# Attention and local aggregation on one core: other orders, halves, a four-bank last feed-forward, and shifted transfers for two thirds of the transposed rows

### What is the reference?

```python
def _L1_conv_ref(x, ...):                       # x: 16 x 32 x 32 x 32, already group-normalised
    k = clip(_connection_counts(x), max 9)      # from |x - upsample(downsample(x))|, summed over channels
    patches = the 9 neighbours of each pixel, zero padded by 1
    sim = cosine similarity of the pixel with each neighbour, over the channels
    order = argsort(-sim); keep the k best neighbours of each pixel
    w = exp(sim_sorted) * sel;  w = w / (w.sum + 1e-8)
    enhanced = sum_j w_j * patch_j + group_norm(x) * gamma + beta
    return enhanced + (relu(enhanced @ w1.T + b1) @ w2.T + b2)

x = x + window_attention(_gn(x), Wq, bq, Wk, bk, Wv, bv, Bbias)   # 4 heads, windows of 16 pixels, softmax
x = x + _L1_conv_ref(_gn(x), gamma, beta, w1, b1, w2, b2)
```

### What was edited?

- Two thirds of `x2T` are no longer transposed. TensorE transposes only the windows of rows 0, 3, 6, ... 30 (11 transposes in 3 groups instead of 32 in 8), ScalarE copies them in 3 copies, and four transfers on the SyncE queue (`shift_windows`) copy from these the other 21 windows inside SBUF, shifted by 34 or 68 partitions, in pieces of 512 bytes. `aggregate` waits for these transfers. GpSimd clears the last window of `x2T` once.
- The first group's input comes in two halves on two queues, is normalised in two halves, and VectorE instead of ScalarE copies its v; the scales of groups 1 to 3 are worked out later. The masks' parameters come in 4 transfers instead of 8. TensorE runs 50 matmuls of no use to the result before its first projection.
- The last group: `wT` is put into two banks and copied by ScalarE and VectorE; the feed-forward's hidden values go into four banks instead of two; VectorE does one of each two relus, and the output half runs in three parts.
- The fixed orders of TensorE, ScalarE, VectorE and SyncE are changed throughout (only the last group's part is shown). Results are stored in halves. The final sums of group 2 move on VectorE from before the similarities of group 3 to both sides of its levels.

```diff
+        ps_wT2 = bank[4]
         ps_band = [[bank[6], bank[7]] * 2] * (G - 1) + [[bank[6], bank[7], bank[2], bank[3]]]
         ps_agg = [bank[6], bank[7]]
-        ps_hid = [bank[0], bank[1]]
+        ps_hid = [[[bank[0], bank[1]]] * 2] * (G - 1) + [[[bank[0], bank[1]], [bank[2], bank[3]]]]
         ps_ends = bank[5]
         ps_rank = bank[5][:, 0:K2 * W]
...
-            sp.dma_start(x_all[:, 0:T], images_of(x_d, 0)).then_inc(s_xin[0], 16)
+            sp.dma_start(x_all[:, 0:BANK], images_of(x_d, 0)[:, 0:BANK]).then_inc(s_xin[0], 16)
+            def by_image(d, i, lo, hi):
+
+                return d.rearrange("(h i c) n -> i h c n", h=HALVES, i=NI)[i, :, :, lo:hi]
+
...
+            def shift_windows(g):
+                sp.wait_ge(s_xTc, 3 * g + 3)
+                sp.wait_ge(s_up, UP * g + UP)
+                after(sp, s_f, g, 1, 0)
+                for first in range(1, 3):
+                    kept, n = REACH - first * PW, (H - first + 2) // 3
+                    sp.dma_start(xT_v[0:kept, first::3], xT_v[first * PW:REACH, 0:3 * n - 2:3]).then_inc(s_win, 16)
+                    n = (H - first + 2) // 3 - (first == 1)
+                    sp.dma_start(xT_v[kept:REACH, first:first + 3 * n - 2:3], xT_v[0:first * PW, 3:3 + 3 * n - 2:3]) \
+                      .then_inc(s_win, 16)
+
...
+            def store_result(g, n):
+                sp.wait_ge(s_fin, 2 * g + n + 1)
+                sp.dma_start(images_of(out_d, g)[:, n * BANK:(n + 1) * BANK], xg(g, n * BANK, BANK)).then_inc(s_out, 16)
...
+            load_k(0)
+            store_v(0)
+            second_k_half()
+            load_v(0)
+            load_k(1)
+            store_v(1)
+            load_v(1)
+            load_k(2)
+            store_v(2)
+            shift_windows(0)
+            load_v(2)
+            load_k(3)
+            shift_windows(1)
+            store_result(0, 0)
+            store_result(0, 1)
+            store_v(3)
+            load_v(3)
+            store_result(1, 0)
+            store_result(1, 1)
+            shift_windows(2)
+            store_result(2, 0)
+            shift_windows(3)
+            store_result(2, 1)
+            store_result(3, 0)
+            store_result(3, 1)
+            sp.wait_ge(s_out, 16 * 2 * G)
 
 
         @block.tensor
...
+            pe.wait_ge(s_init, 1)
+            for _ in range(WARM):
+                pe.matmul(ps_rank, rank0[:, 0:P], rank0[:, :], start=True, stop=True, skip_group_check=True)
...
-            def transpose_x2(g, lo, hi):
-
-                if lo == 0:
+            def transpose_x2(g, c):
+
+                if c == 0:
                     pe.wait_ge(s_x2, g + 1)
                     after(pe, s_fin, g, 2, 0)
-                for b in range(lo, hi):
-                    if b >= 2:
-                        pe.wait_ge(s_xTc, XB * g + b - 1)
-                    for r4 in range(4):
-                        at = (4 * b + r4) * PW
-                        ins = pe.transpose(ps_xT[b % 2][0:REACH, r4 * P:(r4 + 1) * P], x2p[:, at:at + REACH], ident)
-                    ins.then_inc(s_xT, 1)
+                if c == 2:
+                    pe.wait_ge(s_xTc, 3 * g + 1)
+                for k in range(4 * c, min(4 * c + 4, THIRDS)):
+                    at = 3 * k * PW
+                    ins = pe.transpose(ps_xT[c % 2][0:REACH, (k % 4) * P:(k % 4 + 1) * P], x2p[:, at:at + REACH], ident)
+                ins.then_inc(s_xT, 1)
 
             def transpose_weights(g):
                 pe.wait_ge(s_w, g + 1)
                 for b in range(XB // 2):
-                    ins = pe.transpose(ps_wT[0:WIDE, b * P:(b + 1) * P], wpair[:, b * P:b * P + WIDE], ident)
+                    to, at = (ps_wT2, b - 2) if g == G - 1 and b > 1 else (ps_wT, b)
+                    ins = pe.transpose(to[0:WIDE, at * P:(at + 1) * P], wpair[:, b * P:b * P + WIDE], ident)
...
-                                pe.wait_ge(s_xTc, XB * g + 7 + side)
+                                pe.wait_ge(s_xTc, 3 * g + 3 - side)
...
+                    pe.wait_ge(s_win, 16 * 4 * (g + 1))
...
-                if n == 1:
+                if n == 1 and g < G - 1:
...
+                else:
+                    parts = (((0, 0),), ((0, 1), (1, 0)), ((1, 1),))[turn]
...
-                            ins = pe.matmul(ps_agg[n][i * C:(i + 1) * C, :], w2_n[at:at + C, u * P + at:u * P + at + C],
-                                            hid[at:at + C, (2 * n + u) * BANK:(2 * n + u + 1) * BANK], start=False,
-                                            stop=True, skip_group_check=True)
+                        pe.wait_ge(s_half, G)
+                    elif turn == 2:
+                        pe.wait_ge(s_f, G)
+                    if turn > 0:
+                        pe.wait_ge(s_hv, turn)
+                    if turn < 2:
+                        pe.wait_ge(s_hc, 4 * g + 1 + turn)
...
             ffn_hidden(2, None, 1)
-            ffn_out(2)
             channel_sums(3, slice(0, 3))
             channel_sums(3, slice(3, NS))
             neighbour_rows(3)
-            transpose_x2(3, 0, 1)
-            transpose_x2(3, 1, 2)
-            transpose_x2(3, 2, 3)
             channel_sums(3, slice(NS, NQ))
+            ffn_out(2, 0)
             turn_extremes(3)
+            ffn_out(2, 1)
             spread_extremes(3)
-            transpose_x2(3, 3, 4)
-            transpose_x2(3, 4, 5)
             ranks(3)
-            transpose_x2(3, 5, 6)
-            transpose_x2(3, 6, 7)
-            transpose_x2(3, 7, 8)
+            transpose_x2(3, 0)
+            transpose_x2(3, 1)
+            transpose_x2(3, 2)
             transpose_weights(3)
             make_band(3, 0)
             make_band(3, 1)
             aggregate(3, 1)
             ffn_hidden(3, None, 0)
             ffn_hidden(3, None, 1)
-            ffn_out(3)
+            ffn_out(3, 0)
+            ffn_out(3, 1)
+            ffn_out(3, 2)
...
+            act.dma_start(x_all[:, BANK:T], x_d[0:NI].rearrange("b c y x -> (b c) (y x)")[:, BANK:T]).then_inc(s_x0b, 16)
...
-                act.activation(xh[:, :], xg(g), ACT.Identity, bias=nm1[:, gi], scale=rs1[:, gi]).then_inc(s_xh, 1)
+                for lo, n in ((0, BANK), (BANK, BANK)) if g == 0 else ((0, T),):
+                    act.activation(xh[:, lo:lo + n], xg(g, lo, n), ACT.Identity, bias=nm1[:, gi], scale=rs1[:, gi]) \
+                       .then_inc(s_xh, 1)
...
-            def copy_x2T(g, lo, hi):
-                for b in range(lo, hi):
-                    if b == 4:
-                        act.wait_ge(s_up, UP * g + UP)
-                    act.wait_ge(s_xT, XB * g + b + 1)
-                    act.activation(x2T[0:REACH, b * BANK:(b + 1) * BANK], ps_xT[b % 2][0:REACH, :], ACT.Copy) \
-                       .then_inc(s_xTc, 1)
+            def copy_x2T(g, c):
+
+                act.wait_ge(s_xT, 3 * g + c + 1)
+                if c == 1:
+                    act.wait_ge(s_up, UP * g + UP)
+                n = min(4, THIRDS - 4 * c)
+                act.activation(xT_v[:, 12 * c:12 * c + 3 * n - 2:3],
+                               ps_xT[c % 2][0:REACH, 0:n * P].rearrange("p (k c) -> p k c", c=P), ACT.Copy).then_inc(s_xTc, 1)
 
             def copy_wT(g):
                 act.wait_ge(s_wT, g + 1)
-                act.activation(wT[0:WIDE, :], ps_wT[0:WIDE, :], ACT.Copy).then_inc(s_wTc, 1)
+                n = (4 if g < G - 1 else 2) * P
+                act.activation(wT[0:WIDE, 0:n], ps_wT[0:WIDE, 0:n], ACT.Copy).then_inc(s_wTc, 1)
...
-            copy_x2T(3, 1, 2)
             differences(3)
             copy_df(3)
             exp_sims(3)
-            make_base(3)
-            copy_x2T(3, 2, 3)
-            copy_x2T(3, 3, 4)
-            copy_x2T(3, 4, 5)
-            copy_x2T(3, 5, 6)
-            copy_x2T(3, 6, 7)
-            copy_x2T(3, 7, 8)
+            copy_x2T(3, 0)
+            copy_x2T(3, 1)
+            copy_x2T(3, 2)
             copy_wT(3)
             copy_band(3, 0)
             copy_band(3, 2)
             copy_band(3, 6)
             relu(3, 0)
             relu(3, 1)
+            make_base(3)
...
+            def copy_v(n):
+
+                dve.wait_ge(s_v, n + 1)
+                dve.tensor_copy(vs_v[:, 4 * n:4 * n + 4],
+                                ps_v[0][n][:, :].rearrange("p (b a c) -> p b a c", a=LABELS, c=HALVES * D)) \
+                   .then_inc(s_vc, 1)
...
+            def last_relu(g, n):
+                if g < G - 1:
+                    return
+                dve.wait_ge(s_h, 4 * g + 2 * n + 2)
+                dve.tensor_scalar(hid[:, (2 * n + 1) * BANK:(2 * n + 2) * BANK], ps_hid[g][n][1][:, :], b1p[:, 1:2], 0.0,
+                                  ALU.add, ALU.max).then_inc(s_hv, 1)
+
+            def last_wT(g):
+                if g < G - 1:
+                    return
+                dve.wait_ge(s_wT, g + 1)
+                dve.tensor_copy(wT[0:WIDE, 2 * P:4 * P], ps_wT2[0:WIDE, 0:2 * P]).then_inc(s_wTv, 1)
+
             def final(g, n):
```

(166 more changed lines are left out.)

410 lines of the change are left out of this document (187 added, 223 removed).

### What does the profiler show before the change?

One profiled execution on the slowest core, in us unless ns is written; L12 is line 12 of the kernel. 1 busy time (PEld: TensorE's weight loads), 2 busy tenths in 40 slices (PEclk: granted clock), 3 DMA queues, 4 the chain that ended last, 5 costly groups with the idle time before them and its releaser, 6 DMA issues.

```text
span 236.1 us, 9021 instructions
## 1 busy us (share of the span) xinstructions
PE 185.7 (79%) x3972; PEld 134.4 (57%) x3972; DVE 177.7 (75%) x456; ACT 112.5 (48%) x196; POOL 69.4 (29%) x68
## 2 busy tenths in 40 slices
PE   0387898899989979994999979659998496568663
PEld 0054647666768875564978835557877035358400
DVE  2894767898888789999998869977978766854202
ACT  2453663477982225746863335274420556544120
POOL 9899100079200001690000007910000577000000
PEclk9997999999999999997999999979999859889957
DMA  4944113230310320034002300200000002000002
GB/s 145 344 109 140 47 31 65 93 89 6 56 36 3 117 69 6 3 99 83 3 3 93 92 3 4 92 3 0 3 3 4 3 3 89 3 0 3 3 3 89
DMA packets 9175, 12.01 MB, mean 51 GB/s; under 512 B 1840, under 2 KB 6192, under 8 KB 9136
## 3 DMA queue, kind: packets, MB, share of 16 engines
q1 hardware_dynamic: 8192, 10.91, 15.5%
q10 hardware_dynamic: 944, 0.53, 0.9%
HBM read 5.14 MB, written 4.19 MB: 40 GB/s over the span
## 4 chain that ended last, share of the span: by engine, by line
issue 43%; POOL 18%; PE 17%; DVE 8%; POOLq 6%; ACT 5%; DVEq 1%; ACTq 0%
PE bank L674 4%; PE bank L712 3%; PE bank L660 3%; POOL v_slots L1691 3%; POOL k_slots L1675 3%; POOL enh L1736 3%; POOLq L1722 2%; POOL enh L1733 2%; ACT x2T L1066 2%; PE bank L696 2%; POOL up_d L1723 2%; PE bank L565 2%; POOLq L1735 1%; POOL x2T L1726 1%; PE bank L586 1%
## 5 line engine op out<-in xcount | busy, mean ns | idle before, releaser
L1721 POOL TENSOR_TENSOR x2T<-x2p 128x512 f32<-128x512 f32 x4 | 6.5, 1626 | 121.4 <-ACT x2p L994 121.4
L1373 DVE TENSOR_TENSOR planes<-x2p 128x1088 f32<-128x1088 f32 x16 | 24.9, 1599 | 1.4 <-ACT x2p L994 1.4
L1050 ACT ACTIVATE x2T<-bank 102x512 f32<-102x512 f32 x32 | 18.2, 594 | 11.6 <-PE bank L635 11.6
L674 PE MATMUL bank<-planes,x2T 102*32 102x32 f32 x1024 | 16.7, 235 | 6.5 <-issue 5.3
L635 PE MATMUL bank<-par,x2p 128*102 128x128 f32 x128 | 19.8, 292 | 1.4 <-ACT x2T L1050 1.3
L553 PE MATMUL bank<-v_slots,probsT 128*32 128x128 f32 x512 | 18.1, 284 | 3.4 <-DVE attn L1311 3.2
L1066 ACT ACTIVATE x2T<-bank,b1p 128x512 f32<-128x512 f32 x16 | 10.1, 683 | 21.1 <-PE bank L696 21.0
L674 PEld LDWEIGHTS bank<-planes,x2T 102*32 102x32 f32 x1024 | 15.5, 126 | 7.6 <-issue 5.9
L660 PE MATMUL bank<-wT,tapsel 36*102 36x128 f32 x256 | 18.4, 279 | 1.3 <-issue 0.7
L553 PEld LDWEIGHTS bank<-v_slots,probsT 128*32 128x32 f32 x512 | 13.8, 113 | 9.5 <-issue 8.9
L1060 ACT ACTIVATE planes<-bank 102x512 f32<-102x512 f32 x16 | 9.6, 598 | 19.8 <-PE bank L660 19.8
(11 more groups left out here) (155 smaller groups left out, 386.3 us busy)
## 6 DMA issues: line engine op xcount, KB each, us to landing
x_all<-in_x SPq DMA_DIRECT2D x4, 512.0 KB, 4.5
v_mem<-v_sb SPq DMA_DIRECT2D x4, 512.0 KB, 2.6
v_slots<-v_mem SPq DMA_DIRECT2D x28, 64.0 KB, 2.5
out<-x_all SPq DMA_DIRECT2D x3, 512.0 KB, 2.6
k_slots<-k_sb SPq DMA_DIRECT2D x18, 64.0 KB
k_slots<-k_sb SPq DMA_DIRECT2D x24, 32.0 KB, 2.2
out<-x_all SPq DMA_DIRECT2D x2, 256.0 KB, 2.1
par<-in_par SPq DMA_DIRECT2D x1, 337.0 KB, 5.8
```

The source lines that it names most:

```text
L674: ins = pe.matmul(ps_agg[n][i * C:(i + 1) * C, r * W:(r + 1) * W], x2T[0:REACH, at:at + C], band_v[0:REACH, row // R8, row % R8, i, :], st ...
L1050: act.activation(x2T[0:REACH, b * BANK:(b + 1) * BANK], ps_xT[b % 2][0:REACH, :], ACT.Copy) \
L1373: dve.tensor_tensor(plane(q), x2p[:, PW:PW + ROWS], x2p[:, PW + shift:PW + shift + ROWS], ALU.mult) \
```

### How fast was the old version?

| | |
|---|---|
| time, median of 2 runs (lowest to highest) | 242.11 us (237.5 to 246.73) |
| profiled execution, its own time | 237.85 us |
| its span | 236.1 us, 9021 instructions |
| mean granted TensorE clock | 0.94 of full |
| busy: TensorE matmul, VectorE | 185.7 us (79%), 177.7 us (75%) |
| busy: ScalarE, GpSimd | 112.5 us (48%), 69.4 us (29%) |
| DMA | 12.01 MB, mean 51 GB/s |
| the chain that ended last, by engine | issue 43%; POOL 18%; PE 17%; DVE 8%; POOLq 6%; ACT 5% |

### What was expected?

The prediction took the middle to be bound by TensorE and VectorE, whose fixed orders interlock. Its terms, 3 (middle) + 3 (head) + 3 (tail) - 3 (shifts and final sum) = 6 us off 237.5, gave 231.5 us, range 224 to 240.

### What happened to the run time?

Slower: a run takes 15.5% more time than it did.

The changed kernel takes 275.44 us (median of 11 runs, 273.45 to 278.66) against 238.59 us before (median of 10 runs). The executions of one kernel differ by some per cent, the slower ones mostly at a lower granted TensorE clock, so the faster ones alone are compared with each other: their ratio is 1.155, with a 95% interval of 1.150 to 1.161. The forecast was 231.5 us, so it missed by 44 us and in direction.

What follows compares the result with a forecast made beforehand.

Steps and rivals of the forecast that it cites:

- about 4 us of moving and 3 of latency and issue: Shifted transfers of each group: 1.1 MB in pieces of 512 bytes, priced at about 4 us plus 3 us.
- hidden in the middle: Middle groups: the shifts cost no time there; only in the last group the aggregation waits some 2 us longer.
- The rate, 276 GB/s at full share: Shifts: from eight 64 KB transfers with the same pieces, 116 GB/s at a DMA share of 0.42, about 276 GB/s.
- The rival outcome named beside the forecast: Every group: shifts land late and hold up SyncE's queue, 4 us per group, 243 us; chance of slower 0.15.
- Its other half: SyncE's queue: value transfers behind the late shifts come late too, within the same 4 us per group.
- The head: forecast 3 us less: Head: input in halves and v on VectorE; 3 us counted, as values wait for v transfers behind k transfers.
- the 4 us that were forecast: Head: first scores, at 19.97 us before, start about 4 us earlier.
- The 50 added matmuls: Head: the added matmuls run while nothing else is ready; no time was put on for them.
- The middle was forecast at 3 us less: First three groups: fewer transposes and copies give back only 1 us each, as VectorE keeps its work; 3 us.
- 3 us off for four banks and shared relus: Tail: the second hidden half waited for relus; four banks and relus on two engines take off about 3 us.
- 3 us on for the shifts and a final sum: Last group: aggregation waits some 2 us longer for shifts, one more for group 2's final sum ahead of the weights.

### Why was the prediction wrong?

**The main cause, stated outright.** The kernel became 37 us slower mainly because the transfers that shift two thirds of the transposed rows have 68 or 34 partitions. A transfer of 68 partitions ran on 4 and one of 34 on 2 of the 16 DMA engines, so that the four of the last group took 20.5 us from the last copy to the landing, and the aggregation, which multiplies these rows, waited 43.1 us for them over the four groups. With the transfers and this wait left out the kernel took 236.4 us (fastest run 232.8). With each transfer cut into a part of 64 or 32 partitions and a small rest, the same bytes in the same 2108 pieces landed in 9.2 instead of 20.5 us, and the kernel took 243.5 us (fastest 237.7). With the parameter loads back in 8 transfers of 16 partitions as well it took 234.2 us (fastest 233.2), beside 238.6 us (fastest 234.3) for the kernel before on the same chip and 275.4 us (fastest 273.5) for the change.

**How the rows say so.** While the core waited in the last group, the DMA share was 0.21 and then 0.14 of 16 engines, 3.4 and then 2.2 engines at work, until a store of the result ran beside. The page of the profile gives the queue that carries these transfers 15.5% of 16 x 236.1 us before and 19.3% of 16 x 276.9 us after, 270 us more for 8672 more packets, or about 31 ns each; the shifts' pieces are 8432 of these. The four transfers have 748, 340, 340 and 680 pieces. On 4, 2, 2 and 4 engines the busiest engine gets 187 + 170 + 170 + 170 = 697, or an estimated 22 us, beside the 20.5 us measured; dealt evenly to 16 engines all 2108 would be an estimated 4.1 us. With the windows laid out in another order, so that the pieces were 5 KB instead of 512 bytes, the transfers on the same few engines still took 17.5 us and the kernel 262.1 us, so neither the size of a piece nor the number of descriptors was the main cost. The Trainium skill ("DMA: Bandwidth & Descriptors", section "Why a DMA increments its semaphore by 16 and not by 1") states the rule: the slowest dimension of both patterns is looked at, and the largest number up to 16 that divides both is the number of engines. By that rule, the trace agrees: 68 gives 4 and 34 gives 2, as the shares of 0.21 and 0.14 show.

**The step that failed.** The forecast priced the shifts at "about 4 us of moving and 3 of latency and issue: hidden in the middle". The rate, 276 GB/s at full share, was read from loads of the values into SBUF, in transfers of 16 partitions, and multiplied up to all 16 engines; for transfers of 68 and 34 partitions it did not hold. The measured term is 20.5 us in the last group (20.6 to 22.8 in the others) instead of 7; with the wide shape, each transfer cut into 64 and 4 or 32 and 2 partitions, it is 9.2 us. The rival outcome named beside the forecast, shifts that land late in every group, is in the main the one that came, at 275 us and not 243: it was given 4 us per group, and the wait was 10.8 in the mean. Its other half, values held up behind the shifts in SyncE's queue, shows in no wait: the values of the third group were issued only at 93.2 us, right behind the shifts (79.7 us before), but no engine is seen waiting for them.

**"Hidden in the middle" failed too.** Between the last copy of transposed rows and the aggregation TensorE spent only 8.5, 11.9, 18.0 and 4.6 us on what else its order has there in the four groups, less than the 20.5 to 22.8 us that the shifts took; so it waited 14.3, 10.4, 2.6 and 15.9 us, and as it works in program order, the next group's attention waited behind the aggregation. The middle stretches, from x2 of one group to x2 of the next, grew by 11.4, 5.9 and 7.3 us. In the third the wait was only 2.6 us; there TensorE was busy for 42.0 instead of 35.3 us at a granted clock of 0.77, and what lowered the clock is open. With the wide shape and the parameter loads mended the transfers are hidden in the two inner groups, and the aggregation waits 5.6 us in all: 1.0 in the first group and 4.5 in the last.

**The head: forecast 3 us less, measured 5.5 us more.** The parameter loads, joined from 8 transfers of 16 partitions into 4 whose slowest dimension is 2, have by the same rule only 2 engines; the trace doesn't show that directly, but the weights came at 10.5 instead of 7.1 us, and no step of the forecast had looked at them. That made the scores 2.2 us late, and another 3.3 us went between the scores and x2 of the first group. With the 8 transfers back the weights came at 7.1 us and the scores started at 16.6 us, 3.4 us earlier than the 20.0 us of before, near the 4 us that were forecast. But x2 of the first group then started at 46.98 us, beside 46.80 before. So in that run the earlier start was given back before the first group's attention had ended: between the second and the third block of scores TensorE now waits 1.76 us for ScalarE's copy of the turned probabilities, and the first values start at 27.9 us, beside 28.4 us before. The 50 added matmuls, which were to run while nothing else is ready, were not free there either: the first half of the normalised input was ready at 9.3 us, but the first projection stands behind them and started only as the last of them ended, at 10.0 us, beside 9.9 before. Which of the new orders costs the rest was not tested.

**The middle and the tail.** The middle was forecast at 3 us less, for fewer transposes and copies. With both kinds of transfers mended the three stretches sum to 134.6 us instead of 138.6, 4 us less. But that is one execution: in the profiled ones without any shifts and with the shifts alone mended the sum was 139.0 and 140.3 us, with the third stretch at a granted clock of 0.84 instead of 0.96. In the tail the forecast took 3 us off for four banks and shared relus, and put 3 us on for the shifts and a final sum, no change. It is 50.6 us with both mended and 50.7 before, but by luck: without the shifts it is 44.6 us, so the last group's changes are worth some 6 us, and the transfers take them back, with 4.5 us of waiting and with TensorE busy for 31.7 instead of 27.9 us at a clock of 0.73 instead of 0.89. Both terms were sized too small and cancel. The forecast's sum was 231.5 us; the kernel with both mended, which has everything that was priced, takes 234.2.

**The clock is in part a consequence.** Mean granted clock was 0.940 before and 0.825 after, in the profiled executions (0.837 to 0.867 in the other runs of the change). In the last wait for the shifts TensorE had no work and its granted clock fell from 1.00 to 0.50 (2.4 to 1.2 GHz), and the aggregation behind it began before the clock was back. It was 0.69 on average while the aggregation ran (262.0 to 267.4 us), beside 1.00 in the kernel before (217.0 to 222.4 us). TensorE is busy for 10 us more (196.0 instead of 185.7). The 84 transposes less are an estimated 13 us off, and the 50 added matmuls put 8.6 us on, so that an estimated 15 us are left to work at the lower clock. Not all of that clock comes from the waits: with no shifts and no such wait the third middle stretch still had 0.84 and the mean was 0.906 to 0.934.

### What carries over to other kernels?

Before a transfer is priced by a rate, look at its slowest dimension (here the partitions, or the 2 of a "2 by 16" pattern) on both sides. Give it a multiple of 16, or split off a small rest, as 64 + 4 instead of 68; joining two transfers of 16 partitions into one of "2 by 16" can make it slower. In the profile, a long wait for a DMA together with a low DMA share is the sign: 16 times the share tells how many engines work on average, as long as no other transfer runs beside. A rate read from one transfer holds for another only if it is spread over the same number of engines. And a transfer that is to be hidden needs work of its own length between what it waits for and what waits for it, in the fixed order of the engine that waits.

### What did the runs show of the hardware?

- The added SBUF-to-SBUF transfers in pieces of 512 bytes cost the DMA engines about 31 ns per piece (270 us of engine time for 8672 packets). On few engines, pieces of 5 KB ran at 50 GB/s on 1.9 engines (26 GB/s each), against 40 GB/s on 2.2 engines (18 GB/s each) with 512 bytes.
- The first issue of a group's four such transfers took SyncE 0.7 to 0.8 us and the other three 3.6 to 4.5 us. With a tenth of the pieces on the same partitions the first three took 0.6 to 0.9 us and the last 2.3 us; with all the pieces, most of them dealt to 16 engines, each of the eight took 0.6 to 1.2 us. A long issue was thus a sign of many pieces on few engines in this case; what makes it long was not tested.
- The same stretch of work, from the same program, took 48.7 us at a granted clock of 0.84 and 42.4 us at 0.96.
